# An edge-sum kernel: slot products for two batches at once, and a plan that counts two buckets per product

**Trace summary.** One profiled execution on the slowest core, in us unless ns is written; L12 is line 12 of the kernel. 1 busy time (PEld: TensorE's weight loads), 2 busy tenths in 40 slices (PEclk: granted clock), 3 DMA queues, 4 the chain that ended last, 5 costly groups with the idle time before them and its releaser, 6 DMA issues.

```text
span 1718.3 us, 62458 instructions
## 1 busy us (share of the span) xinstructions
PE 1658.1 (96%) x14853; PEld 1573.1 (92%) x14853; DVE 1328.6 (77%) x3884; ACT 1066.1 (62%) x3462; POOL 1166.5 (68%) x1473
## 2 busy tenths in 40 slices
PE   7899999999999999999999999999899999999985
PEld 4699999999999999999999999999799999999953
DVE  7887777777777777777777777777489898899957
ACT  1355555555555555555555555555588888888886
POOL 1477777777777777777777777777555555555536
PEclk9899999999999999999999999999899999999998
DMA  6377778777777787777777887777699999999922
GB/s 165 93 233 238 233 244 255 247 241 237 234 239 239 248 254 248 241 241 232 238 238 248 251 251 240 238 236 240 203 296 304 299 304 297 303 298 302 297 74 72
DMA packets 172834, 412.01 MB, mean 240 GB/s; under 512 B 31283, under 2 KB 46563, under 8 KB 172756
## 3 DMA queue, kind: packets, MB, share of 16 engines
q1 hardware_dynamic: 112956, 259.93, 49.3%
q0 software_dynamic: 52160, 148.16, 26.4%
q10 hardware_dynamic: 7689, 3.60, 1.2%
HBM read 234.52 MB, written 177.03 MB: 240 GB/s over the span
## 4 chain that ended last, share of the span: by engine, by line
PE 84%; DMA 3%; issue 3%; ACT 2%; POOL 2%; POOLq 1%; DVE 1%; SPq 0%; ACTq 0%; DVEq 0%
PE ps L1224 54%; PE ps L1296 21%; PE ps L1182 2%; PE ps L1195 2%; PE ps L1235 1%; DMA arena<-in_feats 1%; PE ps L1186 1%; DMA members<-buckets 1%; POOL buckets L534 1%; ACT arena L1079 1%; ACT arena L1081 1%; DMA buckets<-arena,index 1%; POOL sums L569 1%; DMA buckets<-arena,direct_at 1%; PE ps L1192 1%
## 5 line engine op out<-in xcount | busy, mean ns | idle before, releaser
L1224 PE MATMUL ps<-arena 128*120 128x129 f32 x9084 | 1045.6, 274 | 3.0 <-DVE arena L812 2.4
L1224 PEld LDWEIGHTS ps<-arena 128*120 128x120 f32 x9084 | 1019.8, 183 | 5.6 <-DVE arena L812 3.6
L534 POOL DMA_INDIRECT buckets<-arena,index x757 | 793.1, 1048 | 235.5 <-issue 149.0
L812 DVE TENSOR_SCALAR arena<-slot_no,slot_f 128x360 f32<-128x360 f16 x1514 | 554.1, 419 | 253.4 <-PE ps L1224 226.8
L1023 ACT ACTIVATE arena<-ps 120x387 f32<-120x387 f32 x757 | 373.6, 494 | 370.4 <-PE ps L1224 221.6
L1296 PE MATMUL ps<-mark,members 128*128 128x128 f32 x3648 | 413.4, 276 | 9.8 <-ACT mark L1110 7.2
L1296 PEld LDWEIGHTS ps<-mark,members 128*128 128x128 f32 x3648 | 411.1, 193 | 12.1 <-issue 10.5
L856 DVE TENSOR_SCALAR mark<-node_no,members 128x128 f32<-128x128 f16 x1368 | 363.1, 332 | 57.5 <-DMA members<-buckets 50.3
L569 POOL TENSOR_TENSOR sums<-sums,staged 128x128 f32 x456 | 225.3, 494 | 199.9 <-ACT staged L1098 102.8
L978 ACT ACTIVATE reach<-block_no,arena 128x128 f16<-128x128 f16 x806 | 316.8, 394 | 0.7 <-PE ps L1235 0.7
L1104 ACT ACTIVATE apart<-node_no,members 128x128 f32<-128x128 f16 x456 | 181.0, 397 | 35.4 <-DMA members<-buckets 25.6
(11 more groups left out here) (171 smaller groups left out, 601.7 us busy)
## 6 DMA issues: line engine op xcount, KB each, us to landing
members<-buckets SPq DMA_DIRECT2D x456, 258.0 KB, 3.6
arena<-in_feats SPq DMA_DIRECT2D x201, 516.0 KB
buckets<-sums SPq DMA_DIRECT2D x48, 258.0 KB
buckets<-arena,index POOLq DMA_INDIRECT x757
buckets<-sums SPq DMA_DIRECT2D x49, 129.0 KB
buckets<-sums SPq DMA_DIRECT2D x49, 64.5 KB
xn<-in_x ACTq DMA_DIRECT2D x1, 2800.0 KB
arena<-in_xT SPq DMA_DIRECT2D x11, 250.0 KB, 3.9
```

The lines of the kernel that those rows point to most:

```text
L534: pool.indirect_dma_start(units, bass.IndirectOffsetOnAxis(ap=index[0:SLOTS, s, b:b + 1], axis=0), rows[0:SLOTS, o, :], None).then_inc(sca ...
L812: dve.tensor_scalar(perm[0:TP, b, t, :], slot_no[0:TP, :, :].rearrange("p r b -> p (r b)"), slot_f[0:TP, s, b * TPB + t:b * TPB + t + 1], ...
L1224: mm = pe.matmul(ps[0:SLOTS, MOVED + b, r * ROWF:(r + 1) * ROWF], perm[0:TP, b, t, r * SLOTS:(r + 1) * SLOTS], feat[0:TP, s, b * TPB + t, ...
```

**Starting point.**

- profiled execution, time: 1720.1 us
- profiled execution, span: 1718.3 us
- TensorE matmul busy: 1658.1 us (96%)
- VectorE, ScalarE, GpSimd busy: 1328.6, 1066.1, 1166.5 us
- plan, until the first move on the chain of waits: 0 to 63.1 us

**Task.**

```python
edge_aggr = jnp.zeros((n, HIDDEN)).at[row].add(edge_features)   # row = src, any order
combined = jnp.concatenate([x, edge_aggr, global_expand], -1) @ W_c + b_c
h = softplus(combined @ W1 + b1)
h = softplus(h @ W2 + b2)
x = layernorm(x + h @ W3 + b3)
```

**Patch.** In the loop, one reach tile and one slot product serve two batches: the border of one stands in partitions 0 to 48, of the other in 64 to 112, `goto16` has four columns per pair (two batches, two halves), and VectorE adds the two halves of each batch before ScalarE makes the index. In the plan, two neighbouring buckets are marked by one pass (a value clamped between 0 and 512 above a base), summed by one product, and taken apart afterwards; ScalarE makes shifted copies of the 16-bit source. Counts are copied list by list, and one scan replaces eight. The load of `x` goes from ScalarE's queue to SyncE's.

```diff
-            for k in range(K):
-                mark_bucket(k)          # of_bucket = (key16 == k)
+            for j in range(K2):         # K2 = 25
+                mark_pair(j)
+            def mark_pair(j):
+                wait(dve, pairs_counted, j - 2)
+                if j < GRP:                                   # GRP = 4
+                    source = stair                            # 32 bits
+                else:
+                    source = stairs16[j // GRP % FBUF]        # 16 bits, made by ScalarE
+                low = float(j % GRP * STEP2)
+                dve.tensor_scalar(of_bucket[0:TP, j % 3, :], source[0:TP, :], low + STEP2, low, ALU.min, ALU.max)
...
+            dve.tensor_scalar(key16[0:TP, :], ids_i[0:TP, :], 1.0 / P, 1025.0 - 0.5 + 0.5 / P, ALU.mult, ALU.add)
+            dve.tensor_scalar(key16[0:TP, :], key16[0:TP, :], -1025.0, None, ALU.add)
+            dve.tensor_scalar(half16[0:TP, :], key16[0:TP, :], 0.5, 1024.0 - 0.2421875, ALU.mult, ALU.add)
+            dve.tensor_scalar(half16[0:TP, :], half16[0:TP, :], -1024.0, None, ALU.add)
+            dve.scalar_tensor_tensor(stair[0:TP, :], half16[0:TP, :], float(STEP2 - 2), key16[0:TP, :], ALU.mult, ALU.add)
...
+            dve.wait_ge(pairs_counted, K2)
+            for h, part in enumerate(halves(above16)):
+                dve.tensor_scalar(part[0:K2, 0:both[h]], ps[0:K2, CNT + h, 0:both[h]], 1.0 / STEP2, 1024.0 - 0.2421875,
+                                  ALU.mult, ALU.add)
+            dve.tensor_scalar(above16[0:K2, 0:NBAT], above16[0:K2, 0:NBAT], -1024.0, None, ALU.add)
+            for h, (low, high) in enumerate(zip(halves(odd16), halves(above16))):
+                dve.scalar_tensor_tensor(low[0:K2, 0:both[h]], high[0:K2, 0:both[h]], float(-STEP2),
+                                         ps[0:K2, CNT + h, 0:both[h]], ALU.mult, ALU.add)
+            # TensorE: three products per half (unpack_all, unpack_above, unpack_odd) into PACKED + h
...
-            for o in range(STREAMS):
-                dve.tensor_tensor_scan(incl_by_list[:, o, :], tmp_f[0:KS, 0:TURNS], by_list[:, o, :], ...)
+            dve.tensor_tensor_scan(incl_f[0:KS, :], tmp_f[0:KS, :], by_list[0:KS, :], 0.0, ALU.mult, ALU.add)
...
+            for odd in range(2):        # after both rise products
+                own = slice(odd * ODD, (odd + 1) * ODD)
+                dve.tensor_scalar(goto16[own, :, odd, 0], rise[own, :], 0.125, None, ALU.mult)
+            for odd in range(2):
+                own = slice(odd * ODD, (odd + 1) * ODD)
+                dve.scalar_tensor_tensor(goto16[own, :, odd, 1], rise[own, :], 0.125, goto16[own, :, odd, 0],
+                                         ALU.mult, ALU.subtract)
+            def sum_gotos(c, s):
+                dve.wait_ge(reach_used, c * (CB // 2) + n // 2)
+                wait(dve, index_ready, c - 1)
+                dve.tensor_reduce(goto_f[0:SLOTS, s % 2, 0:n],
+                                  ps[0:SLOTS, GOTO + s % 2, 0:2 * n].rearrange("p (b h) -> p b h", h=2), AX.X, ALU.add)
...
                 if not last or k + 2 < NBAT:
                     permutation(i, k + 2)
+                if b == 0 and (not last or c + 1 < CHUNKS):
+                    sum_gotos(c + 1, s + 1)
...
-                if not ends or k + AHEAD < NBAT:
-                    reached(i * BODY + (k + AHEAD), (k + AHEAD) % RS)
+                if k % 2 == 1 and (not ends or k + AHEAD < NBAT):
+                    reached(i * (BODY // 2) + (k + AHEAD) // 2, (k + AHEAD) // 2 % (RS // 2))
...
-                for b in range(nb):
-                    pe.matmul(ps[:, GOTO + s % 2, b:b + 1], reach[:, (s * CB + b) % RS, :],
-                              goto16[:, bass.ds(c * CB + b, 1)], start=True, stop=True)
+                for j in range(nb // 2):
+                    pe.matmul(ps[:, GOTO + s % 2, 4 * j:4 * j + 4], reach[:, (s * (CB // 2) + j) % (RS // 2), :],
+                              goto16[:, bass.ds(c * (CB // 2) + j, 1), :, :].rearrange("p j a h -> p (j a h)"),
+                              start=True, stop=True)
```

More of the change, by code:

```diff
@@ L37, in gnn_bucketed_edge_sum_mlp_layernorm @@
     KS = K + 1
+    K2 = (K + 1) // 2
+    STEP2 = 512
+    GRP = 2048 // STEP2
+    FARS = -(-K2 // GRP)
+    FBUF = 3
     ROWF = D + 1
@@ L55, in gnn_bucketed_edge_sum_mlp_layernorm @@
     assert (TP * TPB + K * (ROWS - 1)) // ROWS <= SLOTS <= P and ROWS * ROWF <= 512
-    assert ROWS == 3
+    assert TP * TPB * 2 <= STEP2 and 1024 + TP * TPB * GRP <= 2048 and K % 2 == 1 and K % (2 * GRP) == 1
+    assert ROWS == 3 and CB % 2 == 0 and NBAT % 2 == 0 and AHEAD % 2 == 1
     MS = 8
@@ L141, in gnn_bucketed_edge_sum_mlp_layernorm @@
         feat = carve(XS * CB * TPB * ROWF).rearrange("p (s t f) -> p s t f", s=XS, f=ROWF)
+        plan_at = at[0]
         perm = carve(4 * TPB * ROWS * SLOTS).rearrange("p (s t n) -> p s t n", s=4, t=TPB)
         rows = carve(STREAMS * BLK).rearrange("p (s n) -> p s n", s=STREAMS)
+        plan_end, at[0] = at[0], plan_at
+        stair = carve(TILES)
+        stairs16 = [carve(TILES // 2, f16) for _ in range(FBUF)]
+        half16 = carve(TILES // 2, f16)
+        above16 = carve(JB // 2, f16)
+        odd16 = carve(JB // 2, f16)
+        assert at[0] <= plan_end
+        at[0] = plan_end
         border = carve(JB)
@@ L146, in gnn_bucketed_edge_sum_mlp_layernorm @@
         incl_f = carve(JB)
+        by_list = carve(JB)
         tmp_f = carve(JB)
@@ L151, in gnn_bucketed_edge_sum_mlp_layernorm @@
         assert at[0] <= arena_words + 64
-        goto16 = sb("goto16", [P, JB], f16)
+        goto16 = sb("goto16", [P, HALF, 2, 2], f16)
+        border2 = sb("border2", [P, HALF])
+        goto_f = sb("goto_f", [P, 2, CB])
         first_i = sb("first_i", [P, BODIES], i32)
@@ L160, in gnn_bucketed_edge_sum_mlp_layernorm @@
         of_bucket = sb("of_bucket", [P, 3, TILES], f16)
-        to_bucket = sb("to_bucket", [P, 2 * K - 1], f16)
+        to_pair = sb("to_pair", [P, 2 * K2 - 1], f16)
+        unpack_odd = sb("unpack_odd", [P, K2, 2], f16)
+        unpack_above = sb("unpack_above", [P, K2, 2], f16)
+        unpack_all = sb("unpack_all", [1, K2, 2], f16)
         small = sb("small", [P, 12])
@@ L177, in gnn_bucketed_edge_sum_mlp_layernorm @@
         picked = sb("picked", [P, CB * TPB, K])
-        reach = sb("reach", [P, RS, P], f16)
+        reach = sb("reach", [P, RS // 2, P], f16)
         index = sb("index", [P, XS, CB], i32)
@@ L246, in gnn_bucketed_edge_sum_mlp_layernorm @@
         tables16_set = sem("tables16_set")
-        shifted = sem("shifted")
+        keys_a = sem("keys_a")
         keys_made = sem("keys_made")
@@ L250, in gnn_bucketed_edge_sum_mlp_layernorm @@
         local_made = sem("local_made")
-        hot_counts_made = sem("hot_counts_made")
-        hot_counted = sem("hot_counted")
+        unpack_set = sem("unpack_set")
+        halves_made = sem("halves_made")
+        stair_made = sem("stair_made")
+        stairs_made = sem("stairs_made")
+        pairs_made = sem("pairs_made")
+        pairs_counted = sem("pairs_counted")
+        above_made = sem("above_made")
+        odd_made = sem("odd_made")
+        unpacked = sem("unpacked")
         counts_a = sem("counts_a")
         counts_b = sem("counts_b")
+        listed = sem("listed")
         thirds_a = sem("thirds_a")
@@ L270, in gnn_bucketed_edge_sum_mlp_layernorm @@
         goto_a = sem("goto_a")
+        goto_zeroed = sem("goto_zeroed")
+        border2_made = sem("border2_made")
+        goto_summed = sem("goto_summed")
         starts_made = sem("starts_made")
@@ L387, in _ @@
                 load(s, s)
+            xn_v = xn[:, :].rearrange("p (t f) -> p t f", f=D)
+            for a, b in ((0, 112), (112, NP_)):
+                sp.dma_start(xn_v[a:b, :, :], x_v[a:b, :, :]).then_inc(x_loaded, 16)
             sp.wait_ge(zeros_set, 1)
@@ L609, in _ @@
         def _(dve):
-            dve.memset(to_bucket[:, :], 0.0).then_inc(bucket_set, 1)
+            dve.memset(to_pair[:, :], 0.0).then_inc(bucket_set, 1)
+            dve.memset(unpack_odd[:, :, :], 0.0).then_inc(unpack_set, 1)
+            dve.memset(unpack_above[:, :, :], 0.0).then_inc(unpack_set, 1)
+            dve.memset(unpack_all[:, :, :], 0.0).then_inc(unpack_set, 1)
             dve.wait_ge(bucket_set, 1)
-            dve.memset(to_bucket[:, K - 1:K], 1.0).then_inc(bucket_set, 1)
-            dve.wait_ge(ids_loaded, 32)
[L614 to L619, removed]
+            dve.memset(to_pair[:, K2 - 1:K2], 1.0).then_inc(bucket_set, 1)
+            dve.wait_ge(unpack_set, 3)
+            dve.memset(unpack_all[:, :, 0], float(TP * TPB)).then_inc(unpack_set, 1)
+            dve.wait_ge(unpack_set, 4)
+            dve.memset(unpack_all[:, 1:K2, :].rearrange("p (a b) t -> p a b t", b=GRP)[:, :, GRP - 1, 0],
+                       float(-TP * TPB * (GRP - 1))).then_inc(unpack_set, 1)
+            dve.wait_ge(ids_loaded, 32)
```

(152 more changed lines are left out.)

25 lines of the change are left out of this document (12 added, 13 removed).

**Forecast.** The prediction took TensorE to bound the loop, with everything before it waiting for the plan. It summed 1718.7 - 10 (slot products) - 9 (plan) to about 1699 us, 1688 to 1709 in 8 of 10 cases.

**Effect.** Change in run time: -0.19%.

The changed kernel took 1717.63 us in the median (1711.88 to 1721.69), the kernel before 1720.87 us beside it (19 runs each): a ratio of 0.9981, 95% interval 0.9972 to 0.9989. So about 3 us were gained, where 20 had been forecast. The profiled execution took 1717.63 us, its span is 1715.7 us.

A forecast was written before the change was run, and what follows sets the result against it.

The forecast's parts named there:

- TensorE bounds the long middle of this kernel: In the loop over batches, TensorE's chain was said to repeat without a gap: twelve matmul records, four slot products, rank products.
- Slot products, 10 us in the loop: In the loop, two products instead of four should save 0.04 to 0.08 us per chunk, 8 to 16 us over 202.
- The plan, 9 us: Before the loop, 14 us less counting, set against added preparation and a cheaper scan, was to save 9 us net.
- Counting: In the plan before the loop, marks and count products were to last some 24 us, 14 less.
- the unpacking: In the plan, taking pairs apart by two passes each way on VectorE plus products was to cost 3 us.
- Making keys: In the plan, a longer making of keys was to cost 1.5 us.
- The four goto passes: In the plan, four strided passes starting only when both rise products are done were to cost 1 us.
- One scan for eight: In the plan, one scan replacing eight, 3.3 us before, was to return perhaps 0.5 us.
- The way to a slower kernel: In the loop, VectorE's reduction, 0.25 us exposed in each of 202 chunks, would end near 1750 us; slower had 0.06.
- The milder fear: While counting, gaps between pairs would let TensorE's clock fall, eating most of the plan's 9 us; no separate chance given.

**Why the prediction was wrong.**

**Main cause.** The loop is paced by GpSimd, which issues 855 indirect transfers back to back, 1.0 us each and 0.30 us between them: 1155.9 us from the first start to the last before, 1158.7 us after. TensorE's saving lies beside that path: the loop cannot run ahead of the transfers, because ScalarE waits for a scatter to land before it fills those rows again (145.6 us of such waits before, 240.6 us after), and TensorE waits for the tiles that ScalarE makes. Cutting a sixth of the move products from the changed kernel, 168 us of TensorE's time by 0.222 us a product (5.33 us of a full chunk over its 24 products), left it at 1722.05 us beside 1718.42 us of the kernel before and 1717.63 us of the changed one; TensorE waited for ScalarE's tiles instead, 111.8 us in the loop. Leaving out two of fifteen ordinary scatters per body took the kernel before to 1696.86 us, and the changed one to 1675.65 us.

**The whole in parts.** The plan alone made the kernel 12 us faster (1710.28 against 1722.58 us). The slot products for two batches alone made it 9 us slower (1727.22 against 1718.42 us). Added up they give 3 us faster, the measured gain, though by the intervals of both runs the sum is known to within some 6 us only. The forecast added 10 us for the slot products and 9 for the plan (1699.7 us, written as 1699).

**"TensorE bounds the long middle of this kernel": the step that failed.** It rested on a chain of waits that went from matmul to matmul. TensorE was shown as busy for nearly the whole stretch, and yet TensorE's undisturbed body of 16 batches takes 22.4 us (1128.6 us over 50.4 bodies, with the scatters thinned) against the 22.9 us that GpSimd needs (1155.9 us over 50.4). The half microsecond does not show as idle time, because matmul records of 163 ns overlap and a delayed one only overlaps less: 700 us into the kernel before, four slot products held the chain 0.51 us, in the undisturbed chunks around them 0.08.

```profile
700.51 0.51 PE ps L1235 x4
```

Summed from the starts of TensorE's records, 115 to 1180 us, the slot products and what follows them came some 20 us late in the kernel before, and under 1 us with the scatters thinned. The page before had the clue in two rows that the forecast did not use:

```profile
L534 POOL DMA_INDIRECT buckets<-arena,index x757 | 793.1, 1048 | 235.5 <-issue 149.0
...
L545 POOL DMA_INDIRECT buckets<-arena,direct_at x98 | 98.7, 1007 | 29.9 <-issue 21.6
```

Busy and idle time together are 793.1 + 98.7 + 235.5 + 29.9 = 1157.1 us, the whole stretch from first to last scatter; and the idle time, 265.4 us over 855, is 0.31 us each, with "issue" named most often and, after 115 us, no gap above 0.3 us. That is an engine that is full, shown as 68% busy over the span.

The Trainium skill, page "Perfetto Trace Analysis", section "What 'DMA-bound' means", lists among the bounds of a DMA-bound kernel an issuing engine (SP, ACT or POOL) whose sequencer track is solid DMA slices. This trace agrees, but for the fixed gap: GpSimd's own rows at 700 us show one transfer after the other with 0.30 us between them.

**Slot products, 10 us in the loop.** The size was right, the place on the path was not. Chunk by chunk two products held TensorE 0.03 us where four had held it 0.08; with scatters thinned in both kernels the loop was 10.3 us shorter after the change. With all scatters there it was 2.8 us longer. That small loss appeared in both kernels with the slot products for two batches and all else whole (1158.7 us each), and not with the plan alone (1156.5 us). It stands in the transfers and not in new waits: they kept GpSimd busy 894.1 and 894.9 us in the two kernels with these slot products, 891.8 and 890.2 us in the two without, with the same fixed gap between them. That is one profiled execution of each, and why the transfers took longer stays open.

**The plan, 9 us.** The forecast of 9 us included the four passes that make `goto16` (the goto passes). The plan alone brought the first scatter 11.0 us forward; with the slot products for two batches it was 6.3 us. Counting was sized well: 22.4 us from first product to first pass on the sums, forecast 24, and 38.2 before. So was the unpacking, 2.5 us, forecast 3. Two terms were too small. Making keys was to cost 1.5 us and put counting back by 4.3 us: its first pass alone took 3.42 us, and 2.38 us with the plan alone, where GpSimd has no larger `goto16` to clear. The four goto passes were to cost 1 us and took 3 us more between the rise products and the first move (57.09 - 48.73 = 8.36 us against 63.12 - 57.74 = 5.38): 1.05 us a pass into every fourth place, where a pass into neighbouring places had taken 0.58. One scan for eight saved 1.7 us (1.83 against 3.56), more than the 0.5 forecast, but between the copy of the counts and the rise products nothing was left of it (8.90 against 8.88 us): copying the counts list by list took ScalarE 1.60 us, and the next pass over places 1.61 us where it had taken 1.05. Together: 15.8 us less counting, less 4.3 for the keys, 2.5 for the unpacking and 3.0 for the goto passes, is the 6.0 us by which the first move came earlier.

**The way to a slower kernel** that was named, VectorE's new reduction exposed in each chunk, did not come. It took 157 ns, and the moves waited for permutations only 2.9 us in the whole kernel. The milder fear, that TensorE's clock would fall while counting, took little: the granted clock was 1.00 up to 25 us and 0.91 from 25 to 45 us, and counting took less than forecast. It fell to 0.50, the 1.2 GHz level, from 45 to 60 us (0.72 before), where TensorE had waited for VectorE's passes; the rise products in that stretch took 3.07 us in both kernels.

**What to carry to other kernels.**

Add busy time and idle time of each engine over the stretch, and divide the idle time by the number of instructions: where that is one small step, and no single wait is longer than the step, the engine is full, however low its busy share. When two engines run within some per cent of each other, work taken from the one behind shows nothing until the other has less too; here the plan alone, 12 us faster, was the better kernel. And price the preparation that a cheaper loop asks for (a strided layout, a larger memset) by its own rows: it lay on the path, and the loop's saving did not.

**What the runs showed of the hardware.**

An indirect transfer of 120 rows cost GpSimd about 1.0 us, and at least 0.30 us passed before the next. Where GpSimd had time to wait, the median was 996 ns; where it was full, 1012 to 1017 ns. Single ones took up to 1.64 us with time to wait, and up to 1.58 us where it was full. The mean fell from 1048 to 1022 ns when two of fifteen went; whether the rest of the traffic or GpSimd itself sets those 26 ns is not shown.

VectorE's passes stretched where GpSimd cleared SBUF beside them: the same pass over 1,612 numbers took 2.38 us, and 3.42 us where a GpSimd memset of 1.43 us ran in its time. In the kernel before, the first of two equal passes over 806 numbers took 1.74 us beside GpSimd's memsets and the second 0.57 us after the last of them; with the larger `goto16` to clear, and the plan of before, the first took 3.15 us and the second again 0.57. The Trainium skill, page "GPSIMD Engine Reference", section "Key points", says that GpSimd shares its SBUF interfaces with VectorE, with contention when VectorE runs in a 2-port performance mode or has two SBUF inputs. The traces agree that the two contend; no row shows the mode of these passes.

Writing 404 16-bit numbers per partition from PSUM took VectorE 0.58 us into neighbouring places and about 1.05 us into every fourth one: the multiplying pass with 64 partitions in place of 128, the subtracting one with 64 in both.
